# SyncE's order of requests in a two-layer selective scan: the C slice moved behind the next B slice

### What is the reference?

```python
def step(hst, inp):
    dt_t, B_t, C_t, x_t = inp
    dA = jnp.exp(dt_t[:, :, None] * A)
    hst = hst * dA + (dt_t * x_t)[:, :, None] * B_t[:, None, :]
    y = jnp.einsum('bds,bs->bd', hst, C_t)
    return (hst, y)
...
_, ys = jax.lax.scan(step, h0, inputs)      # 512 inner channels, 16 states
y = jnp.transpose(ys, (1, 0, 2)) + xm * D_param
```

### Which lines change?

In each pass of the loop SyncE now asks for B of step s and then for C of step s - 1, where it had asked for B and C of the same step. The C slice of the last step follows after the loop, at place 31.2. The buffers, the waits of each request and all other engines stay. The second hunk restricts a reset, made while the program is generated, to the one engine (ScalarE) that uses the value.

```diff
             for s in range(STEPS):
                 yield s - B_RING + 1 + AT["load"]
                 slice_in(bs[s % B_RING], s, B_RING, 0, "dbx", b_in)
-                slice_in(cs[s % C_RING], s, C_RING, NS, "mul", c_in)
+                if s:
+                    slice_in(cs[(s - 1) % C_RING], s - 1, C_RING, NS, "mul", c_in)
+            yield STEPS - B_RING + 1 + AT["load"]
+            slice_in(cs[(STEPS - 1) % C_RING], STEPS - 1, C_RING, NS, "mul", c_in)
...
-            if i == FIRST_IT:
+            if e == "act" and i == FIRST_IT:
                 table["now"] = None
```

### Where does the old version spend its time?

How to read it: one execution, slowest core, us unless ns; L and a number is a source line. 1 busy time by engine, 2 the same in 40 slices (tenths; PEclk the granted TensorE clock), 3 DMA queues, 4 the chain that set the end, 5 groups by cost and what they waited for, 6 DMA issues and landing times.

```text
span 5588.7 us, 53381 instructions
## 1 busy us (share of the span) xinstructions
PE 4454.7 (80%) x15736; PEld 2303.5 (41%) x15736; DVE 4889.9 (87%) x5146; ACT 3458.5 (62%) x6180; POOL 4081.3 (73%) x2847
## 2 busy tenths in 40 slices
PE   4577888888888888888888888888888888888766
PEld 1233444444444444444444444444444444444323
DVE  3749999999999999999999999999999999999482
ACT  2345666767666666766666676766666676666351
POOL 2718787877878787777888787787878778787271
PEclk8678899999999999999999999999989999999775
DMA  4517676766767666666767676676767667676161
GB/s 146 191 61 231 212 231 210 227 219 211 236 200 232 217 225 220 214 230 205 228 221 228 208 228 226 208 234 209 230 208 225 216 218 232 204 232 213 56 212 49
DMA packets 350126, 1146.07 MB, mean 205 GB/s; under 512 B 38789, under 2 KB 79274, under 8 KB 349834
## 3 DMA queue, kind: packets, MB, share of 16 engines
q1 hardware_dynamic: 305674, 1088.05, 60.3%
q10 hardware_dynamic: 44160, 54.60, 3.0%
HBM read 1123.47 MB, written 19.04 MB: 204 GB/s over the span
## 4 chain that ended last, share of the span: by engine, by line
DVE 48%; PE 21%; issue 10%; ACT 7%; POOL 7%; DMA 6%; SPq 1%; DVEq 0%; ACTq 0%; POOLq 0%
DVE hw L966 23%; DVE ps L952 12%; DMA bs<-bc_scratch 5%; POOL hw L984 4%; DVE u L796 4%; PE ps L1139 3%; PE ps L853 3%; PE ps L1148 2%; DVE mx L1347 2%; PE ps L1131 2%; ACT da L902 1%; PE ps L1200 1%; PE ps L677 1%; DVE stats L594 1%; PE ps L868 1%
## 5 line engine op out<-in xcount | busy, mean ns | idle before, releaser
L984 POOL TENSOR_TENSOR hw<-hw,cs 128x1024 f32<-128x1024 f32 x1024 | 2420.0, 2363 | 865.1 <-DVE hw L966 827.3
L966 DVE TENSOR_TENSOR_SCAN hw<-da,ps 128x1024 f32<-128x1024 f32 x1024 | 2335.0, 2280 | 77.5 <-PE ps L853 11.0
L902 ACT ACTIVATE da<-dt,a_neg 128x510 f32<-128x510 f32 x2048 | 1331.8, 714 | 366.0 <-DVE hw L966 364.1
L952 DVE TENSOR_TENSOR ps<-ps,bs 128x1024 f32<-128x1024 f32 x1024 | 1255.5, 1226 | 119.9 <-DMA bs<-bc_scratch 66.7
L991 POOL TENSOR_TENSOR hw<-hw 128x512 f32<-128x512 f32 x1024 | 1301.3, 1271 | 70.8
L853 PE MATMUL ps<-hw,ident 128*128 128x512 f32 x2048 | 1141.3, 663 | 133.5 <-POOL hw L991 132.0
L672 PE MATMUL ps<-hT,w_in 128*128 128x512 f32 x1024 | 510.4, 633 | 163.7 <-ACT sz L774 84.9
L853 PEld LDWEIGHTS ps<-hw,ident 128*128 128x128 f32 x2048 | 386.4, 207 | 578.0 <-issue 276.6
L1313 ACT ACTIVATE pts<-ps,mcur 128x256 f32<-128x256 f32 x1024 | 400.5, 475 | 238.2 <-PE ps L1236 236.5
L549 ACT ACT_TABLE_LOAD x351 | 450.3, 1283 | 6.4
L1347 DVE TENSOR_REDUCE mx<-ps 128x2 f32<-128x512 f32 x512 | 330.9, 680 | 98.7 <-PE ps L1207 98.3
(11 more groups left out here) (186 smaller groups left out, 6008.6 us busy)
## 6 DMA issues: line engine op xcount, KB each, us to landing
bs<-bc_scratch SPq DMA_DIRECT2D x1024, 512.0 KB, 5.0
cs<-bc_scratch SPq DMA_DIRECT2D x1024, 512.0 KB, 4.1
xhat<-in_x ACTq DMA_DIRECT2D x16, 512.0 KB, 4.6
gate<-gates_scratch ACTq DMA_DIRECT2D x64, 128.0 KB, 5.1
x_b<-in_x ACTq DMA_DIRECT2D x16, 512.0 KB, 6.9
x_scratch<-x_b ACTq DMA_DIRECT2D x16, 512.0 KB, 2.9
x_c<-x_scratch ACTq DMA_DIRECT2D x16, 512.0 KB, 6.2
out<-x_c ACTq DMA_DIRECT2D x32, 256.0 KB, 4.4
```

The lines of the kernel that those rows point to most:

```text
L902: ins = nc.scalar.activation(da[q % (AHEAD + 1)][:, k, :, 1:S], dt_[:, c, :].rearrange("p (b s) -> p b s", b=GB)[:, :, 1:S], ACT.Exp, scal ...
L952: nc.vector.tensor_tensor(z, dxp.unsqueeze(1).broadcast_to([P, 2, T]), bs[s % B_RING][:, :, :], ALU.mult)\
L966: nc.vector.tensor_tensor_scan(tile[:, :, :].rearrange("p n t -> p (n t)"), da[s % (AHEAD + 1)][:, :, :, :].rearrange("p n b s -> p (n b s)"),
L984: nc.gpsimd.tensor_tensor(tile[:, :, :], tile[:, :, :], cs[s % C_RING][:, :, :], ALU.mult)\
```

### What were the times without the change?

| what | value |
|---|---|
| time, median of 3 runs | 5597.71 us (5597.52 to 5597.84) |
| profiled execution, its own time | 5590.43 us |
| its span | 5588.7 us |
| busy: VectorE / GpSimd / ScalarE / TensorE | 87% / 73% / 62% / 80% |
| VectorE multiply by B (L952) / scan (L966), x1024 each | 1226 / 2280 ns |
| GpSimd multiply by C (L984) / add (L991), x1024 each | 2363 / 1271 ns |
| B request to landing, median | 5.0 us |
| C request to landing, median | 4.1 us |
| share of 16 DMA engines taken by the queue of these requests | 60.3% |

### What did the forecast say?

VectorE was taken to bound the kernel; nearly all of its 66.7 us of waits on B could go, two thirds were counted as kept, 45 us, giving 5553 us, with a range of 5528 to 5584 us.

### What happened to the run time?

Faster: a run takes 1.1% less time than it did.

The changed kernel took 5535.31 us (median of five runs, 5520.86 to 5538.66), against 5597.52 us for the kernel before in the same comparison. The ratio is 0.9892, with a 95% interval of 0.9877 to 0.9907: faster by 1.1%, some 62 us. The profiled execution is the quickest of the five, with a span of 5519.1 us, so its rows show a little more than the median gained. Both traces hold 53381 instructions: the second hunk of the diff neither added nor removed any.

What follows compares the result with a forecast made beforehand.

Steps and rivals of the forecast that it cites:

- the bound is VectorE and the touched idle time is its wait on B: VectorE nearly always busy between ramp and end; SyncE's order touches only its B slice wait, 66.7 us in 79 of 1024 steps.
- SyncE's queue order makes this wait: SyncE stands at the C request, waiting for GpSimd's multiply of two steps before; B behind it is held although its buffer is free.
- nearly all of the 66.7 us can go: VectorE's waits on B: B would wait only for its own buffer, leave 2 us earlier in one case, and land in time.
- one case: VectorE idle 0.90 us until 2479.22; B, asked for at 2474.18, would leave at about 2472.2 and land at 2477.2.
- a third of it would be lost to other waits: VectorE would run sooner into waits on TensorE, ScalarE and GpSimd; two thirds of 66.7 us taken as kept, 45 us.
- C would not come late for GpSimd: C request still leaves when its buffer is free, with a whole step more before GpSimd needs it.
- the strongest way to a slower kernel: Early B shares DMA engines, C late for GpSimd: 0.3 us in a fifth of steps, 60 us, 5612 us; slower: chance 0.04.
- the last C request of a scan: At a scan's end it stands behind the next scan's row store, several microseconds before VectorE's last scan; GpSimd shouldn't wait.

### Why was the prediction right, and which term was too small?

**The main cause.** In the kernel before, SyncE's B request stood behind a C request that waited for GpSimd to free a C buffer, although the B buffer was already free; VectorE, the engine that sets the pace, paid for it. With the change B leaves 0.03 us after its buffer is free where it had left after 1.3 us, and lands 4.4 us after that, not 5.0 (medians). VectorE's waits on B fell from 66.7 us in 79 steps to 11.8 us in 11, and the time from 5597.5 to 5535.3 us. Five kernels that differ in when B can leave or land line up by that one wait. (The second column is worked out from the timeline, in steps 2 to 31 of all scans; the waits are those of the profiled execution, whose own time is in the fourth column.)

| kernel | B's buffer free until B landed, median us | VectorE's wait on B, us | time of that execution, us | median time, us |
|---|---|---|---|---|
| old order, four C buffers | 3.8 | 5.4 | 5519.2 | 5521.2 |
| the change | 4.4 | 11.8 | 5520.9 | 5535.3 |
| changed order, B held until GpSimd's multiply is done | 5.3 | 33.8 | 5555.8 | 5569.6 |
| before | 6.4 | 66.7 | 5590.4 | 5597.5 |
| old order, B held until GpSimd's add is done too | 7.1 | 169.4 | 5710.8 | 5705.9 |

**That the bound is VectorE and the touched idle time is its wait on B: right.** Of the 69.6 us between the two profiled spans, 67.6 us are VectorE's idle time and 54.9 us of those (66.7 - 11.8) are its wait on B.

**That SyncE's queue order makes this wait: right.** SyncE's request starts when its own wait ends and holds what is behind it: at one scan's start GpSimd's multiply ended at 2798.91 us, C left at 2798.93 and B at 2799.30, though the B buffer was free at 2797.35. The Trainium skill, Perfetto Trace Analysis, section "DMA Instruction — HWDGE (DVE, Sync)", says that a request's start in the profile is the moment when all its semaphores are satisfied; these 0.02 us agree. Keeping the old order but giving C four buffers gave 5521.2 us: there B left 0.03 us after its buffer was free and landed after 3.7 us. So it is C's wait in front of B that cost the time, and the reordering is one way to get rid of it. The Trainium skill, Perfetto Trace Analysis, section "Optimization Strategy", says that a gap repeating on the busiest engine can mean too few buffers for the next tile. That run agrees, with one turn: the buffers that were short were GpSimd's C buffers, not those that the starved engine reads.

**That nearly all of the 66.7 us can go: right in kind, a little high.** 82% went (54.9 us). The prediction had read one case, a step 2 whose B landed after 5.0 us, and taken the median landing for all. Sorted by step, 43.5 of the 66.7 us were in steps 2 and 3 of a scan, 29.5 us of it in step 3 alone. At one of these places ScalarE had asked for 256 KB of gates and 512 KB of the residual while the B request was held: the B transfer took 8.23 us, and VectorE waited 2.71 us. Where landings are so long an earlier release doesn't cover every case: 9.0 of the remaining 11.8 us are nine waits in step 3, and in each of them B left 0.03 us after its buffer was free and landed after 7.4 to 7.8 us. The Trainium skill, DMA: Bandwidth & Descriptors, section "Issuing engines are not separate DMA queues", says that requests from different engines run on the same 16 DMA engines and interleave; the long landing agrees with that, but no run here took ScalarE's loads away.

**That a third of it would be lost to other waits: wrong, and this is the term that was mis-sized.** The prediction took two thirds of 66.7 us, 45 us, since VectorE would run into other waits sooner; 62 us came, for 54.9 us of waits removed. Other waits of VectorE did not take over: its longest one, on TensorE in the attention block, became shorter (who waited for whom, us, times, longest; before, then after):

```profile
DVE mx L1347 <- PE ps L1207: 98.3, 57, 18.4
DVE mx L1350 <- PE ps L1210: 78.6, 55, 18.4
```

In the other direction the exchange is alike: B held until GpSimd's add was done too brought 102.7 us more of waits and 108.8 us more of time. A wait of the engine that is busy nearly all the time between ramp and end was worth at least its full length here. No row stood behind the discount. Without it the sum would have given 5531 us, 4 us from the measured time, and that too would have been partly luck, as 11.8 us of the waits stayed. Why the gain is above the waits removed (62 against 54.9 us, and 69.6 us between the spans of the profiled executions) stays open. The wait on TensorE fell too when B was held longer (84.3 us), so it doesn't follow the waits on B. TensorE's mean granted clock rose from 0.902 to 0.909 of full speed between the two profiles, but it doesn't order the kernels: with B held until GpSimd's multiply it was 0.903 and with four C buffers 0.904, at spans of 5554.0 and 5517.4 us.

**That C would not come late for GpSimd: wrong, but without much cost.** C lands after 5.0 us where it took 4.1, and GpSimd's waits on it rose from 26.1 to 74.0 us, 38.3 us of them in step 2 of a scan. With four C buffers these waits were gone and the median time was only 14 us lower, about 4 us of it in the ramp and with intervals that overlap. GpSimd had 734.1 us of waits for the scan to absorb them. This was also the strongest way to a slower kernel, a late C priced at 60 us: C did come late, by 47.9 us more of GpSimd's waits, but GpSimd doesn't set the pace, and the price was not paid. That the last C request of a scan, now behind the store of the next scan's rows, wouldn't hold GpSimd was right: it left up to 9.2 us after its buffer was free, but GpSimd's multiply of that step waited in no scan for its C slice.

**What share is the release and what the order: not settled.** With the changed order but B held until GpSimd's multiply was done, as before the change, the kernel took 5569.6 us. By time 34 us of the 62 us hang on the earlier release and some 27 us on B going first, which let it land after 4.1 us instead of 5.0; by VectorE's waits on B it is 22.0 us and 32.9 us. Both are real: in the old order with B held until GpSimd's add was done too, which moves the release the other way and leaves the landing nearly unchanged (4.8 us), the kernel took 108.8 us more.

### What carries over to other kernels?

In a queue that runs its requests in program order, look at what each request waits for: one that waits for a slow consumer belongs behind one whose buffer is already free, or needs buffers enough not to wait. The view of the queue's own waits shows it, as long waits for an engine that doesn't use the tile the starved engine is waiting for. When the engine that starves is the one that sets the pace, count the removed wait at its full length, as it came out here, before discounting it.

### What was not expected of the hardware?

Two 512 KB requests in quick succession on one queue do not share their delay evenly: whichever stood second landed later. With C 0.36 us in front of B, in the kernel before, it was 4.1 us for C and 5.0 us for B (medians); with B 0.37 us in front of C (changed order, B held until GpSimd's multiply) it was 4.1 us for B and 5.0 us for C; with C 1.35 us in front of B (old order, B held until GpSimd's add too) it was 4.7 and 4.8 us. And the second request can itself take longer to issue: in the kernel before, 34 of the 1024 B requests, in many different steps, kept SyncE for over 0.8 us, up to 1.84 us, where 0.32 to 0.43 us is usual; none of the C requests in front did. With B in front it was 49 of the C requests and no B request, and with 1.35 us between them one B request. What makes some of them long was not looked into.
